# Masks moved to the odd key tile, and side matmuls dealt six and four, in a graph network kernel

**Trace summary.** How to read it: one execution, slowest core, us unless ns; L and a number is a source line. 1 busy time by engine, 2 the same in 40 slices (tenths; PEclk the granted TensorE clock), 3 DMA queues, 4 the chain that set the end, 5 groups by cost and what they waited for, 6 DMA issues and landing times. The chain is left out here.

```text
span 3096.5 us, 40466 instructions
## 1 busy us (share of the span) xinstructions
PE 2851.9 (92%) x12588; PEld 1802.9 (58%) x12588; DVE 2460.0 (79%) x3676; ACT 1720.7 (56%) x1852; POOL 1671.7 (54%) x1046
## 2 busy tenths in 40 slices
PE   8999999999999998989998779898989999989885
PEld 6788777887787776768876444343434443434321
DVE  6888987888888978778887988697979797968631
ACT  5676666666665665657664024554454555445553
POOL 4445555654654443445543116666666666666775
PEclk9999999999999999999999779999999999999987
DMA  9999998999997876879996448788887878777774
GB/s 366 343 342 349 338 344 314 346 334 335 355 341 279 316 290 223 284 246 358 352 335 226 121 139 214 194 214 197 204 207 197 213 201 209 198 200 200 169 172 100
DMA packets 173399, 802.49 MB, mean 259 GB/s; under 512 B 18241, under 2 KB 23745, under 8 KB 107713
## 3 DMA queue, kind: packets, MB, share of 16 engines
q1 hardware_dynamic: 139296, 681.63, 61.6%
q0 software_dynamic: 32256, 117.45, 19.6%
q10 hardware_dynamic: 1696, 1.58, 0.2%
HBM read 674.77 MB, written 2.10 MB: 219 GB/s over the span
## 5 line engine op out<-in xcount | busy, mean ns | idle before, releaser
L550 DVE TENSOR_TENSOR adj_lo<-raw,adj_hi 128x2048 fp32r<-128x2048 f32 x512 | 1200.2, 2363 | 247.6 <-ACT adj_hi L370 240.9
L370 ACT ACTIVATE adj_hi<-raw 128x2048 fp32r<-128x2048 f32 x512 | 978.4, 1916 | 491.6 <-DMA raw<-adj_t_dram 338.1
L1008 ACT ACTIVATE E<-psum 128x512 f32<-128x512 f32 x1024 | 575.5, 595 | 579.9 <-PE psum L1117 433.0
L939 POOL TENSOR_TENSOR E_pair<-E 128x1024 f32<-128x1024 f32 x240 | 598.6, 2494 | 304.1 <-DMA E_sum<-E_pair 131.0
L1255 DVE CUSTOM_DVE_ANT_0 masked<-psum,mask_q 128x512 bf16<-128x512 f32 x896 | 570.7, 685 | 110.5 <-PE psum L1075 106.8
L450 PE MATMUL psum<-adj_hi,x_hi 128*128 128x512 f32 x2048 | 587.3, 409 | 37.9 <-POOL x_lo L333 18.5
L1117 PE MATMUL psum<-QB,K 98*128 98x512 f32 x1024 | 583.4, 604 | 0.0
L457 PE MATMUL psum<-adj_lo,x_hi 128*128 128x512 f32 x2048 | 556.5, 394 | 15.8 <-DVE adj_lo L550 15.6
L453 PE MATMUL psum<-adj_hi,x_lo 128*128 128x512 f32 x2048 | 557.7, 395 | 3.5 <-issue 3.5
L1115 PE MATMUL psum<-mask_t,ident_b 128*128 128x512 bf16 x1024 | 413.0, 403 | 68.7 <-ACT E L1008 68.2
L450 PEld LDWEIGHTS psum<-adj_hi,x_hi 128*128 128x128 f32 x2048 | 385.1, 191 | 150.3 <-issue 40.2
(11 more groups left out here) (149 smaller groups left out, 2044.3 us busy)
## 6 DMA issues: line engine op xcount, KB each, us to landing
raw<-adj_t_dram SPq DMA_DIRECT2D x448, 1024.0 KB, 7.1
E_sum<-E_pair POOLq DMA_DIRECT2D x224, 512.0 KB, 5.2
raw<-adj_dram SPq DMA_DIRECT2D x64, 1024.0 KB, 6.9
raw_q<-adj_dram SPq DMA_DIRECT2D x128, 512.0 KB, 5.0
raw_t<-adj_t_dram SPq DMA_DIRECT2D x128, 512.0 KB, 4.5
K<-E SPq DMA_DIRECT2D x96, 64.0 KB, 2.0
out_dram<-y SPq DMA_DIRECT2D x8, 256.0 KB, 2.5
w_sb<-weights_dram ACTq DMA_DIRECT2D x1, 960.0 KB, 8.5
```

Source lines behind the costliest of these rows:

```text
L370: act.activation(adj_hi[:, slot, :], raw[:, slot, :], ACT.Copy, **sums)\
L550: nc.vector.tensor_tensor(adj_lo[:, slot, :], raw[:, slot, :], adj_hi[:, slot, :].bitcast(F32), ALU.subtract)\
L939: pool.tensor_tensor((E_pair if q else E_sum)[:, part_], E[:, q % 2, part_], E[:, 2 + q % 2, part_], ALU.add).then_inc(pair_added, 1)
L1008: act.activation(E[:, exp_slot(t), h * CHUNK:(h + 1) * CHUNK], bank(h % 2), ACT.Exp)\
```

**Old kernel.**

| | before |
|---|---|
| median of 3 runs | 3094.91 us (3093.98 to 3101.45) |
| the profiled execution's own time | 3098.43 us |
| span of the profiled execution | 3096.5 us |
| TensorE matmul busy | 2851.9 us (92%) |
| VectorE busy | 2460.0 us (79%) |
| ScalarE busy | 1720.7 us (56%) |
| GpSimd busy | 1671.7 us (54%) |
| one maximum, VectorE, line 1255, x896 | 685 ns |
| one addition E_pair, GpSimd, line 939, x240 | 2494 ns |
| store into E_sum, 512 KB, x224, from issue to landing | 5.2 us (median) |
| in the chain of waits: store into E_sum, addition E_pair | 8%, 7% of the span |

**Computes.**

```python
attn = jnp.einsum('nhc,mhc->hnm', q, k) / np.float32(np.sqrt(C))
mask = adj == 0.0
neg = jnp.where(mask[None], -jnp.inf, attn)
m = jnp.max(neg, axis=-1, keepdims=True)
e = jnp.where(mask[None], 0.0, jnp.exp(neg - jnp.where(all_inf, 0.0, m)))
denom = jnp.sum(e, axis=-1, keepdims=True)
alpha = e / jnp.where(denom == 0.0, 1.0, denom)
out = jnp.einsum('hnm,mhc->hnc', alpha, v)
```

**Change tried.** In even tiles TensorE now gets up to six side matmuls, and in odd tiles up to four, less in the tiles that do other work. VectorE makes the masks in the odd tile, after its first two side items, where it made them at the start of the even tile before. GpSimd's addition waits for one mask less of each kind.

```diff
-                    count = (4 if t % 2 == 0 else 6) - busy.get(t, 0)
+                    count = (6 if t % 2 == 0 else 4) - busy.get(t, 0)
...
-                            pool.wait_ge(mask_t_ready, min(PAIRS * c + q + 3, PAIRS * NC))
-                            pool.wait_ge(mask_q_ready, min(4 * (QT * (c + 1) + 1) + q + 2, 4 * NT))
+                            pool.wait_ge(mask_t_ready, min(PAIRS * c + q + 2, PAIRS * NC))
+                            pool.wait_ge(mask_q_ready, min(4 * (QT * (c + 1) + 1) + q + 1, 4 * NT))
...
-                        if t % 2 == 0 and t + 2 < NT:
-                            make_mask_t(c, t // 2 + 1)
-                        elif t % 2 == 0 and with_prep:
-                            make_mask_t(c + 1, 0)
-                        if t % 2 == 0 and with_prep and quarter_of(c, t // 2):
-                            make_mask_q(*quarter_of(c, t // 2))
-                        j = sides(order[t], c, base, j)
+                        if t % 2 == 0:
+                            j = sides(order[t], c, base, j)
+                        else:
+                            j = sides(order[t][0:2], c, base, j)
+                            if t + 1 < NT:
+                                make_mask_t(c, t // 2 + 1)
+                            elif with_prep:
+                                make_mask_t(c + 1, 0)
+                            if with_prep and quarter_of(c, t // 2):
+                                make_mask_q(*quarter_of(c, t // 2))
+                            j = sides(order[t][2:], c, base, j)
```

**Outcome.** Slower: a run takes 1.5% more time than it did.

| | before | after |
|---|---|---|
| median | 3094.91 us (5 runs, 3090.51 to 3101.45) | 3141.61 us (5 runs, 3138.41 to 3157.74) |
| ratio, 95% interval | | 1.0147, 1.0115 to 1.0179 |
| profiled execution: own time, span | 3098.43, 3096.5 us | 3157.74, 3155.8 us |
| six chunks, from copy of QB to copy of QB | 936.1 us | 989.6 us |
| one chunk, mean of these | 156.0 us | 164.9 us |

The changed kernel is 47 us, or 1.5%, slower. The execution profiled is the slowest of the five; it is some 16 us above their median, so differences read from its profile are somewhat larger than those of the medians. The six chunks are the second to the seventh, which do all the kinds of work: maxima for the next chunk and finishing of the previous one. (The first took 156.3 us before and 157.0 us after, so a chunk without finishing work was hardly touched.)

What follows compares the result with a forecast made beforehand. No engine was taken as full; three interlocking loops of waits among TensorE, VectorE, ScalarE and GpSimd bound the last stage. About a third of at most 7.6 us a chunk, 18 us in all, gave 3077 us, range 3048 to 3106.

Steps and rivals of the forecast that it cites:

- The diff adds no instruction: Last stage, eight chunks: no instruction is added; two masks of 0.70 us each only move behind two odd-tile maxima.
- GpSimd gets its permission most of a tile earlier, so its waits for masks go: GpSimd's loop, last stage: permission comes with the odd tile's masks, so most of 103.4 us of mask waits goes.
- its waits for the store: GpSimd waiting for the accumulating store into E_sum, 83.0 us: part of the mask waits was to return here.
- A gain of about 18 us, at most 53: Last stage: at most 7.6 us a chunk, 53 over seven chunks; about a third expected, 2.5 a chunk, 18 in all.
- The strongest way to slower: VectorE lags four banks, TensorE waits 0.3 us in each of 112 pairs: about 3129 us; slower by over 0.3%: 0.20.

**Why the prediction was wrong.**

The forecast was 3077 us, faster by 18 us; measured were 3141.6 us, slower by 47 us (ratio 1.0147, 1.0115 to 1.0179).

**The main cause.** It is VectorE's finishing work of the previous chunk (divide, mix, a copy and the norm): the change made it run beside GpSimd's additions, and there it took 94.3 us instead of 29.9 in the six chunks that were compared (the second to the seventh of the eight). GpSimd's additions (2.4 to 2.7 us each, two in a pair of tiles) start when VectorE has made the masks. The finishing operations stood ahead of the masks, so they ran while GpSimd was idle, most of them at 0.69 us each. With masks in the odd tile after two of only four maxima, they come two maxima, 1.2 us, behind GpSimd's release and run against its additions: the second operation of the mix (a product into xr) took 3.1 us in the mean, the last of the divide (a product into att) 2.3 us, one of the four scalings of y in the norm 1.28 instead of 0.34 us. TensorE filled its four side banks meanwhile, and its wait for a bank at the one side matmul behind the mix, which the kernel before did not have, was 21.4 us in six chunks, the longest 3.7 us. With the finishing operations moved to where GpSimd waits for the masks, one tile later, and the places of the masks and the rule of dealing left as changed, they took 30.1 us, this wait 0.7 us, and the kernel 3089.3 us: 52 us back, more than all of the loss. Moved behind the even tile's maxima, with the load of each tile unchanged, they took 51.4 us (a third of the excess was left), and the kernel 3116.5 us, 25 us back. And the first chunk, which has no finishing work, took 157.0 us against 156.3 before, where each of the six took 164.9 against 156.0.

**It takes both halves of the change.** The dealing of six and four alone gave 3090.5 us (0.9995, no difference). The masks in the odd tile with the dealing of before gave 3067.4 us (0.9917, 0.9889 to 0.9944). Only together do they lose. With four maxima between the masks and the mix, this fell into the gap between the two additions: its three operations took 0.69 to 0.77 us each in the chunk looked at, and TensorE waited 1.2 us for a bank behind it, not 3.65 us. Of that kernel's finishing operations some still collided (65.2 us in six chunks), and it was the fastest of all. Moving the finishing operations behind the masks in the kernel before also made them long (63.8 us) and cost nothing (3095.8 us), as the masks and the spread of the maxima (small operations on the row maxima, lines 1302 and 1304) took 26 us less. So long finishing operations need not cost time. That it costs when they leave TensorE without a free side bank fits the waits: TensorE waited for VectorE 22.9 us in six chunks of the kernel before, 45.4 us in the fastest kernel and 88.2 us in the changed one. It is argued from these numbers, not tried by itself.

**A second cost, its cause open.** The new dealing takes the gain of the mask move away even where nothing of the finishing work is there to be held. In the first chunk three kernels with masks in the odd tile and the new dealing do the same work, in 153.8, 157.0 and 158.3 us; with the dealing of before it is 150.4 us, and with the new dealing but the masks ahead of the odd tile's maxima 148.4 us. So two maxima ahead of the masks seem to be too many behind an even tile of six. No run takes this apart.

**Point by point.**

- *"The diff adds no instruction", so VectorE's work was taken as constant.* This is the step that failed. The instructions stayed 3676, but VectorE was busy for 71 us more. The finishing work has no term in the sum, so its growth, 64.4 us in six chunks, was put at nothing. Its operations take 0.7 us or less in a kernel whose order keeps them apart from GpSimd's additions, and the change took that order away.
- *GpSimd gets its permission most of a tile earlier, so its waits for masks go.* GpSimd's loop did get faster, but by another way. ScalarE's waits for GpSimd went from 86.0 to 5.4 us in six chunks, and TensorE's for ScalarE from 36.0 to 2.7 us. But GpSimd's waits for the masks, of which most were to go, grew from 112.3 to 183.3 us. They did not go even where the masks moved without the new dealing (109.2 us); there its waits for the store fell instead, from 94.6 to 57.9 us, which the forecast had growing.
- *A gain of about 18 us, at most 53.* The mask move by itself, with the dealing of before, gained 27 us (3067.4 us), inside that bound and in the forecast direction. As GpSimd's waits for the masks did not fall, the forecast's step does not explain it, and that the direction came out is in part luck. The interaction with the dealing was not seen.
- *The strongest way to slower: TensorE waits for a mask made just before its use, and 3129 us.* The number is near, the mechanism is not the main one. In the changed kernel these waits were 22.5 us in six chunks, 0.23 us a pair against the 0.3 us supposed, so they are a real part of the loss; but they were 67.9 us in the kernel with the finishing operations ahead of the masks, which took 3089.3 us. That kernel is still 22 us slower than the one with the dealing of before (3067.4 us), whose waits for the mask are 5.3 us; that these waits are the 22 us is argued from the rows and was not tried. With six maxima in the even tile and masks in the odd one these waits were 12.9 to 67.9 us in all four kernels, which fits the second cost above.
- *TensorE's clock was not in the forecast.* After a stretch of 8 us in which TensorE was busy for 5.55 us, the clock granted was 0.57. Over the six chunks it was 0.94 against 0.97 of full speed. With two levels, 1.2 and 2.4 GHz, that is about 119 us at the lower one against 56 us (989.6 x 0.12 and 936.1 x 0.06). If TensorE set the pace in all of the difference, 63 us, half of it, 31 us, would be the clock's. That is a rough upper bound, from clocks rounded to two places, and of the slowest of the five executions. Over its whole span that one had a clock of 0.945, where the execution at the median had 0.951 and the profiled one of the kernel before 0.957. The clock's share is part of the loss and not beside it; that the stalls lowered the clock is argued from such stretches.

**What to carry to other kernels.**

A duration in a profile belongs to the order it was measured in. Where one engine's start is tied to another's progress, list what else the second engine ran in the idle stretch that this tie made, before the tie is moved. And two edits that are neutral or good alone can meet: here the distance between GpSimd's release and the next operation that its additions can hold, two maxima or four, went with 1.5% slower and 0.8% faster.

**What the runs showed of the hardware.**

Several of VectorE's operations with all operands in SBUF were held until GpSimd's addition, which also works in SBUF, had ended. In one mix of the changed kernel the first operation took 1.97 us and ended 0.55 us after the end of the first addition, the second took 3.54 us and ended 0.56 us after the end of the second; both take 0.69 us alone. Operations with one tile as input were held too: a copy of 128x512, 0.43 us alone, took 2.48 us in the kernel with the dealing of before. Others kept their time beside an addition: the maximum, which reads PSUM and a mask in SBUF (685 ns in the mean before, 686 ns after), and the reciprocal of one SBUF tile (949 ns in both). The Trainium skill, page "SBUF — State Buffer", section "Who interferes with whom", states such a rule: a VectorE instruction with two SBUF inputs contends with a GpSimd instruction that reads SBUF, and one side fully blocks. The trace agrees for the mix, with these 1.97 and 3.54 us.

The smallest operation could lose the most: the spread of four maxima per partition, 0.17 us when alone, took 2.80 us in one case of the kernel before. It and the copy have one input, so they are not the two-input case.

The same section says that whoever issues first gets the ports for the whole instruction. The profile does not bear this out here: the xr product is recorded from 2241.82 us and the addition from 2242.14 us, and it was the product that was held. The start of an operation on GpSimd is not sharp in the profile (this addition is recorded as starting inside the store's issue ahead of it), so this stays open.
